# Cross attention's scores on row tiles of 32 rows, and engine loops written out

## The diff under test

Two things are changed. The keys lose their zeros: they are stored as 128 rows x 77 columns per group of 4 heads, and each head's scores are a matmul of its own, with 32 rows of qT as weights (32 x 128) and 77 columns of keys moving. The four heads of a group stand on four row tiles of TensorE and write four PSUM banks, bank h for head h of every group. The reads of VectorE follow the new order in PSUM; the clearing of the key block on GpSimd is gone, and the keys are copied in 4 instructions rather than 16. And every `Fori` in projections, cross attentions and MLP becomes a Python loop, so that each engine's program is straight-line code there. Self-attention is not touched.

```diff
@@ project_qkv, iterations: the same edit in cross_attention (run, sync) and in mlp (all five engines)
-            with eng.Fori(0, CHUNKS - 1) as it:
+            for it in range(0, CHUNKS - 1):
                 body(it, False)
             body(CHUNKS - 1, True)
...
@@ context_keys
-            pool.memset(kblk[:], 0.0).then_inc(zeroed, 1)
...
-            dve.wait_ge(zeroed, 1)
             for c in range(KC):
                 dve.wait_ge(filled, 2 * KC + c + 1)
-                for h in range(GROUP):
-                    r = slice(h * DH, (h + 1) * DH)
-                    out = kblk[r, :, c, h * CTX:(h + 1) * CTX]
-                    src = psum[r, c, 0:BATCH * CTX].rearrange("p (b n) -> p b n", b=BATCH)
...
+                out = keys[:, :, c, :]
+                src = psum[:, c, 0:BATCH * CTX].rearrange("p (b n) -> p b n", b=BATCH)
...
@@ cross_attention, TensorE, a tile's scores
                     for c in range(KC):
-                        last = pe.matmul(psum[:, S_BANK + c, 0:GW], qT[s][:, c, t * P:(t + 1) * P],
-                                         kblk[:, s, c, :], start=True, stop=True)
+                        for h in range(GROUP):
+                            r = slice(h * DH, (h + 1) * DH)
+                            last = pe.matmul(psum[:, S_BANK + h, c * CTX:(c + 1) * CTX], qT[s][r, c, t * P:(t + 1) * P],
+                                             keys[r, s, c, :], start=True, stop=True)
                     last.then_inc(scores_filled.sem, 1)
@@ cross_attention, VectorE
-                    scores = psum[:, S_BANK:S_BANK + KC, 0:GW].rearrange("p g (h n) -> p g h n", h=GROUP)
-                    by_head = row_max[:].rearrange("p (g h) -> p g h", g=KC)
+                    scores = psum[:, S_BANK:S_BANK + GROUP, 0:KC * CTX].rearrange("p h (g n) -> p h g n", g=KC)
+                    by_head = row_max[:].rearrange("p (g h) -> p h g", g=KC)
...
-                    dve.tensor_tensor(probs[i % 3][:].rearrange("p (g h) n -> p g h n", g=KC), scores,
-                                      by_head.unsqueeze(3).to_broadcast([P, KC, GROUP, CTX]),
+                    dve.tensor_tensor(probs[i % 3][:].rearrange("p (g h) n -> p h g n", g=KC), scores,
+                                      by_head.unsqueeze(3).to_broadcast([P, GROUP, KC, CTX]),
                                       ALU.subtract).then_inc(scores_emptied.sem, 1)
```

More of the change, by code:

```diff
@@ L774, in _, with context_keys @@
             scale_o(ALL_STEPS - 1)
-def context_keys(nc, const, name, ctx_d, wk_d, wv_d, norms, biases, kblk, values, jobs):
+def context_keys(nc, const, name, ctx_d, wk_d, wv_d, norms, biases, keys, values, jobs):
     ident, ones, minus_half, sp_alone, dve_alone = const
@@ L799, in context_keys @@
         psum = ctx.enter_context(nc.psum_tensor(f"{name}_psum", [P, BANKS, 512], F32))
-        loaded, zeroed, veps_made, rstd_made = sem("loaded"), sem("zeroed"), sem("veps_made"), sem("rstd_made")
+        loaded, veps_made, rstd_made = sem("loaded"), sem("veps_made"), sem("rstd_made")
         steps, normed, filled, emptied = sem("vector_steps"), sem("normed"), sem("filled"), sem("emptied")
@@ L861, in _ @@
             weights.make_lo(dve, 0)
-            dve.wait_ge(zeroed, 1)
             for c in range(KC):
                 dve.wait_ge(filled, 2 * KC + c + 1)
-                for h in range(GROUP):
-                    r = slice(h * DH, (h + 1) * DH)
-                    out = kblk[r, :, c, h * CTX:(h + 1) * CTX]
-                    src = psum[r, c, 0:BATCH * CTX].rearrange("p (b n) -> p b n", b=BATCH)
[L869 to L872, removed]
+                out = keys[:, :, c, :]
+                src = psum[:, c, 0:BATCH * CTX].rearrange("p (b n) -> p b n", b=BATCH)
+                if biases:
+                    dve.tensor_scalar(out, src, kbias[:, c:c + 1], None, ALU.add).then_inc(emptied, 1)
+                else:
+                    dve.tensor_copy(out, src).then_inc(emptied, 1)
             for b in range(BATCH):
@@ L882, in _ @@
             weights.ready(dve)
-            dve.wait_ge(emptied, 2 * KC + KC * GROUP + BATCH)
+            dve.wait_ge(emptied, 3 * KC + BATCH)
         @block.tensor
@@ L976, in cross_weights, with cross_attention @@
                for i, (n, d) in enumerate(sources.items())]
-def cross_attention(nc, const, name, first, x_d, out_d, oT_d, w, vectors, q_bias_d, kblk, values):
+def cross_attention(nc, const, name, first, x_d, out_d, oT_d, w, vectors, q_bias_d, keys, values):
     ident, ones, minus_half, sp_alone, dve_alone = const
-    GW = GROUP * CTX
     N = BATCH * TILES
@@ L1151, in _ @@
                     load_y(0, s)
-            with sp.Fori(0, CHUNKS - 1) as it:
+            for it in range(0, CHUNKS - 1):
                 body(it, False)
@@ L1497, in _ @@
             body(0, False)
-            with sp.Fori(1, N - 1) as it:
+            for it in range(1, N - 1):
                 body(it, False)
@@ L1515, in _ @@
             norm(0, 0, 0)
-            with pool.Fori(0, N - 1) as it:
+            for it in range(0, N - 1):
                 for s in SLOTS:
@@ L1573, in _ @@
             body(0, False)
-            with pe.Fori(1, N - 1) as it:
+            for it in range(1, N - 1):
                 body(it, False)
@@ L1604, in _ @@
             body(0, False)
-            with act.Fori(1, N - 1) as it:
+            for it in range(1, N - 1):
                 body(it, False)
@@ L1670, in _ @@
             body(0, False)
-            with dve.Fori(1, N - 1) as it:
+            for it in range(1, N - 1):
                 body(it, False)
@@ L1691, in two_layers @@
         with ExitStack() as held:
-            kblk = held.enter_context(nc.sbuf_tensor("kblk0", [P, BATCH * KC * GROUP * CTX + 96], F32))
-            kblk = kblk[:, 0:BATCH * KC * GROUP * CTX].rearrange("p (b c n) -> p b c n", b=BATCH, c=KC)
+            keys = held.enter_context(nc.sbuf_tensor("keys0", [P, BATCH * KC * CTX + 24], F32))
+            keys = keys[:, 0:BATCH * KC * CTX].rearrange("p (b c n) -> p b c n", b=BATCH, c=KC)
             values = held.enter_context(nc.sbuf_tensor("values0", [CTX, BATCH, D], F32))
@@ L1696, in two_layers @@
             context_keys(nc, const, "c", context, t["ca_wkT"], t["ca_wvT"],
-                         ((t["g_kca"], t["b_kca"]), (t["g_vca"], t["b_vca"])), None, kblk, values, jobs)
-            cross_attention(nc, const, "d", True, xn, after_cross, oT, w, (t["g_qca"], t["b_qca"]), None, kblk, values)
+                         ((t["g_kca"], t["b_kca"]), (t["g_vca"], t["b_vca"])), None, keys, values, jobs)
+            cross_attention(nc, const, "d", True, xn, after_cross, oT, w, (t["g_qca"], t["b_qca"]), None, keys, values)
         mlp(nc, const, after_cross, after_mlp, t["w1T"], t["w2T"], t["b1"], t["b2"], t["g_out"], t["b_out"])
         with ExitStack() as held:
-            kblk = held.enter_context(nc.sbuf_tensor("kblk1", [P, BATCH * KC * GROUP * CTX + 96], F32))
-            kblk = kblk[:, 0:BATCH * KC * GROUP * CTX].rearrange("p (b c n) -> p b c n", b=BATCH, c=KC)
+            keys = held.enter_context(nc.sbuf_tensor("keys1", [P, BATCH * KC * CTX + 24], F32))
+            keys = keys[:, 0:BATCH * KC * CTX].rearrange("p (b c n) -> p b c n", b=BATCH, c=KC)
             values = held.enter_context(nc.sbuf_tensor("values1", [CTX, BATCH, D], F32))
@@ L1705, in two_layers @@
             context_keys(nc, const, "f", context, t["l1_wkT"], t["l1_wvT"], None, (t["l1_bk"], t["l1_bv"]),
-                         kblk, values, jobs)
+                         keys, values, jobs)
             cross_attention(nc, const, "g", False, after_mlp, out, None, w,
-                            (t["l1_gain"], t["l1_bias"], t["l1_bo"]), t["l1_bq"], kblk, values)
+                            (t["l1_gain"], t["l1_bias"], t["l1_bo"]), t["l1_bq"], keys, values)
 def kernel(**inputs):
```

## What the kernel has to compute

```python
def _mha(q, k, v, wq, wk, wv, wo):
    q, k, v = q @ wq.T, k @ wk.T, v @ wv.T
    # split in H = 16 heads of dh = 32
    scores = jnp.einsum('bhqd,bhkd->bhqk', qh, kh) / jnp.sqrt(jnp.float32(dh))
    o = jnp.einsum('bhqk,bhkd->bhqd', jax.nn.softmax(scores, axis=-1), vh)
    return o.transpose(0, 2, 1, 3).reshape(b, lq, -1) @ wo.T

def layer0(q, k, v, ...):                      # k = v = the context
    q = _ln(q, g_sa, b_sa)
    q = q + _mha(q, q, q, sa_wq, sa_wk, sa_wv, sa_wo)
    q = _ln(q, g_qca, b_qca)
    k, v = _ln(k, g_kca, b_kca), _ln(v, g_vca, b_vca)
    q = q + _mha(q, k, v, ca_wq, ca_wk, ca_wv, ca_wo)
    h = _ln(q, g_out, b_out)
    return q + (relu(h @ ffn_w1.T + ffn_b1) @ ffn_w2.T + ffn_b2)     # 2048 hidden columns

def layer1(query, key_value, ...):             # key_value = the context
    Q, K, V = query @ Wq.T + bq, key_value @ Wk.T + bk, key_value @ Wv.T + bv
    # the same attention over 77 keys, 16 heads of 32
    x = context @ W_o.T + b_o + query
    return (x - mean(x)) / sqrt(var(x) + LN_EPS) * ln_gamma + ln_beta
```

## The kernel as it stood

| what | before |
|---|---|
| time, median of 3 runs | 4060.88 us |
| the profiled execution, its own time | 4057.84 us |
| its span in the profile | 4056.0 us |
| TensorE busy (PE) | 3742.9 us, 92% |
| TensorE weight loads (PEld, overlap PE) | 2383.5 us, 59% |
| VectorE busy (DVE) | 2445.6 us, 60% |
| ScalarE busy (ACT) | 1679.5 us, 41% |
| GpSimd busy (POOL) | 1798.6 us, 44% |

### Its profile

The page is one execution under the profiler, slowest core; times in us unless marked ns, Lnnn a source line. Parts: engine busy times, 40 slices in busy tenths (PEclk is TensorE's granted clock), DMA queues, the critical chain, the costliest instruction groups (busy, mean ns, idle before and its releaser), DMA issues. The chain is left out here.

```text
span 4056.0 us, 51312 instructions
## 1 busy us (share of the span) xinstructions
PE 3742.9 (92%) x20224; PEld 2383.5 (59%) x20224; DVE 2445.6 (60%) x2825; ACT 1679.5 (41%) x2905; POOL 1798.6 (44%) x493
## 2 busy tenths in 40 slices
PE   7996999999999999999998589887899999968887
PEld 6883444444444444444442467665788888856665
DVE  5546777777777777777772465663643344236666
ACT  2111666666666666666665133333211111113343
POOL 0002788778877887778777021121100000003333
PEclk9995999999999999999999799998999999989999
DMA  5545002020201202020000311101201000031111
GB/s 202 217 187 117 19 14 60 22 63 22 55 19 36 49 14 61 22 63 15 19 14 11 116 42 42 62 31 52 81 26 37 21 21 21 11 127 40 50 56 42
DMA packets 115659, 221.06 MB, mean 55 GB/s; under 512 B 5725, under 2 KB 22109, under 8 KB 112402
## 3 DMA queue, kind: packets, MB, share of 16 engines
q1 hardware_dynamic: 110962, 209.59, 16.7%
q10 hardware_dynamic: 4512, 8.91, 0.6%
HBM read 134.08 MB, written 83.89 MB: 54 GB/s over the span
## 5 line engine op out<-in xcount | busy, mean ns | idle before, releaser
L715 DVE TENSOR_REDUCE b_part_max<-b_psum 128x1 f32<-128x1024 f32 x1024 | 1205.9, 1219 | 486.5 <-PE b_psum L606 486.0
L701 ACT ACTIVATE b_probs<-b_psum 128x512 f32<-128x512 f32 x2048 | 1115.2, 595 | 702.4 <-PE b_psum L622 694.6
L540 POOL TENSOR_TENSOR b_added<-b_added,b_probs 128x2048 f32<-128x2048 f32 x288 | 1327.1, 4608 | 138.3 <-ACT b_probs L701 101.8
L622 PE MATMUL b_psum<-b_q_stack,b_k_stack 98*128 98x512 f32 x2048 | 769.2, 448 | 21.0 <-ACT b_probs L701 21.0
L622 PEld LDWEIGHTS b_psum<-b_q_stack,b_k_stack 98*128 98x128 f32 x2048 | 344.7, 188 | 627.9 <-ACT b_probs L701 418.6
L606 PE MATMUL b_psum<-b_k_stack,b_q_stack 96*128 96x512 f32 x2048 | 591.8, 408 | 32.6 <-DMA b_k_stack<-k_hi_scratch 26.3
L632 PE MATMUL b_psum<-b_probs,b_v 128*32 128x512 f32 x4096 | 545.8, 605 | 0.0
L606 PEld LDWEIGHTS b_psum<-b_k_stack,b_q_stack 96*128 96x128 f32 x2048 | 389.4, 194 | 157.3 <-DVE b_part_max L715 42.5
L1597 ACT ACTIVATE m_relu<-m_psum,m_b 128x512 f32<-128x512 f32 x128 | 88.1, 688 | 544.7 <-PE m_psum L114 538.3
L540 POOL TENSOR_TENSOR b_added<-b_probs 128x2048 f32<-128x2048 f32 x32 | 146.9, 4590 | 285.1 <-ACT b_probs L701 285.1
L1510 POOL TENSOR_TENSOR m_rstd<-m_veps,minus_half 128x4 f32<-128x4 f32 x8 | 11.5, 1440 | 574.8 <-DVE m_veps L1625 574.8
(11 more groups left out here) (209 smaller groups left out, 5251.5 us busy)
## 6 DMA issues: line engine op xcount, KB each, us to landing
b_q_stack<-q_hi_scratch SPq DMA_DIRECT2D x64, 256.0 KB, 4.4
b_k_stack<-k_hi_scratch SPq DMA_DIRECT2D x16, 1024.0 KB, 12.9
a_xin<-x ACTq DMA_DIRECT2D x8, 1024.0 KB, 9.4
xn_scratch<-a_xn SPq DMA_DIRECT2D x8, 1024.0 KB, 6.1
q_hi_scratch<-a_qThi SPq DMA_DIRECT2D x8, 1024.0 KB, 4.0
q_lo_scratch<-a_qTlo SPq DMA_DIRECT2D x8, 1024.0 KB, 6.1
k_hi_scratch<-a_kThi SPq DMA_DIRECT2D x8, 1024.0 KB, 4.2
k_lo_scratch<-a_kTlo SPq DMA_DIRECT2D x8, 1024.0 KB, 8.8
```

What stands on the lines that cost most here:

```text
L540: pool.tensor_tensor(total, first_term, probs[g % PBUF][:], ALU.add).then_inc(adds, 1)
L622: pe.matmul(psum[:, SCORE_BANKS + n % SB, :], kst[place(s)[1]][:, h, kt * P:(kt + 1) * P], qst[s % QBUF][:, h, :], start=True, stop=True). ...
L701: act.activation(probs[g % PBUF][:, h, :], psum[:, SCORE_BANKS + n % SB, :], ACT.Exp, scale=SCALE).then_inc(exped, 1)
L715: dve.tensor_reduce(part_max[s % 2][:, u // PARTS, u % PARTS:u % PARTS + 1], psum[:, first:first + WIDE, :].rearrange("p b n -> p (b n)"), ...
```

## Expected

The prediction took TensorE to bound the kernel where the change acts. From 4061 us it took 38 for the scores, 5 for the loops and 2 for the keys, giving 4016 us, range 3980 to 4056.

## Measured

Run time went down by 0.57%.

The changed kernel takes 4036.07 us, the median of 5 runs (4033.31 to 4038.54), against 4057.78 us for the kernel before in the same session: a ratio of 0.9943, 95% interval 0.9928 to 0.9958. That is 21.7 us less. The profiled execution took 4036.5 us, its span is 4034.7 us.

What follows compares the result with a forecast made beforehand.

Steps and rivals of the forecast that it cites:

- What bounds the stages: First cross attention and MLP: TensorE bounds the kernel, busy 180.88 of 200 us mid-stage (VectorE 123.33), 598.70 of 600 in MLP.
- The price of the scores: Cross-attention scores on row tiles: 1.0 to 1.3 us per tile instead of 2.2, about 64 us less over 64 tiles.
- feared serial weight loads: Row-tiled scores: loads of different row tiles do not overlap, 3.2 us per tile, 4118 us; slower in general given 0.11.
- How much of it stays: Transposes behind the scores already wait for VectorE to empty a bank; 60% of 64 us stays, 38 us.
- The loops: Written-out loops, all stages: constant waits replace computed ones and loop-edge pauses of up to 2.4 us; 5 us gained.
- The keys without zeros: Gaps between stages: keys without clearing and with 4 copies give perhaps 2 us.

## Looking back

### Why the prediction was right in direction and range, and high in its gain

The forecast was 4016 us with a range of 3980 to 4056; the kernel took 4036.07 us (4057.78 before), faster by 21.7 us where 45 were forecast.

**What bounds the stages: right.** TensorE was busy 422 of 475 us inside the first cross attention, and a shorter TensorE step did shorten the stage.

**The price of the scores: right.** The forecast took the product with the values as the model for row tiles (32 passes in 1.0 us) and expected 1.0 to 1.3 us per tile instead of 2.2. The trace has 1.06 us instead of 2.18, 72 us over 64 tiles. The feared serial weight loads, which would have made the kernel slower, did not come: 32 loads of 128 columns were busy 0.98 us together, with 0.18 us for a single one. The 25 ns a load from which that fear was worked out was an average over loads that already lay over each other (a single load of 32 columns lasts 0.11 us in the trace before). The Trainium skill, "TensorE: Matmul & The Clock Gate", section "The mechanism" of Part 3, says that weight loads overlap running matmuls when they go to different row groups; by that rule, the trace agrees.

**How much of it stays: the term that was mis-sized.** The forecast kept 60% of 64 us, 38 us, on the ground of waits behind the scores. The measured gain in the two stages is 10.6 + 6.2 = 16.8 us, 28% of the 60 us by which the score steps shrank there. Two costs of about equal size took the rest, and only the first was in the forecast, which gave it 26 us. The lower clock was put at nothing, and that is the larger part of the miss.

- *Waits of about 21 us.* The transposes of the probabilities need banks that VectorE empties, and VectorE's path from the scores' start to that point is as long as before (7.2 us before, 7.1 after, in a tile of the second stage). The wait there went from 0.35 to 1.31 us. With VectorE's row maximum left out of both kernels, this wait grew by half as much in the second stage, and the change brought 34.8 us instead of 21.7 (27.0 instead of 16.8 us in the two stages). In the first stage the wait is for the hand-over TensorE, ScalarE, VectorE, and did not care about the row maximum (it grew by 11.5 us with it and by 12.9 without).
- *Clock of about 19 us.* The granted clock of TensorE falls from 0.97 and 0.99 to 0.93 and 0.94 in the two stages; the time at 1.2 GHz grows from 84 to 148 us. In the kernel before, few such falls lie inside a chunk. In the changed kernel they come in pairs per chunk of the second stage, for instance from 3693 us on, behind tiles in which TensorE had paused 1.31 us twice, between transposes and matmuls of heads.

The test of both is the kernel in which five full-size matmuls were put behind each tile's row-tiled scores. They held TensorE for 81 us, and the kernel became only 32 us slower, at a time of 4064.58 us; the waits before the transposes fell to those of the wide scores or below, and the time at 1.2 GHz to 103 us, most of the way from 148 to 84. A second kernel, with wide scores made short by rounding to float32r (0.67 us a tile, no row tiles), lost two thirds of its 97 us in the same two ways and took 4024.26 us. So **the main cause of the measured outcome is that the score steps gave back 60 us of TensorE time, of which some 40 us went into waits for VectorE's unchanged path and into a lower TensorE clock.** The split is read from one execution of each kernel and is an estimate, good to a few microseconds at best. Waits and clock are not independent either, since a pause can precede a fall of the clock; no run here varies one and holds the other.

The Trainium skill, "TensorE: Matmul & The Clock Gate", section "What's actually happening" of Part 1, says that a gate lets TensorE run at half or full rate according to how busy it has been. The records agree, they show 0.5 and 1.0 only.

**The loops: size wrong, and not an addend.** The forecast gave 5 us to the written-out loops, from pauses of up to 2.4 us in the first cross attention that looked like loop edges. Those were waits for VectorE: with the loops written out a pause of 2.45 us is still 2.44 us long. Alone the loops brought nothing (4057.05 us, ratio 1.0002, 0.9992 to 1.0012). But without them the row tiles brought only 0.1% (4053.61 us, 0.9990, 0.9980 to 0.9999), where both together bring 0.57%. So the loops are worth nothing with wide scores and about 0.47%, 19 us, with row tiles. With row tiles in a hardware loop TensorE pauses 3.4 and 2.6 us behind the jump at two edges of the second stage, with a block of 16 KB of code loaded meanwhile, and 175 us are spent at 1.2 GHz instead of 148. Loops saved 33 code packets before (126 against 159) and save 1 now (170 against 171), and in two turns of the second cross attention the old loop loads no code packet where the longer one loads 18: its body is no longer held between the turns. The longer stages, pauses included (535.4 and 440.4 against 532.3 and 431.1 us), explain 12 us. The runs of that kernel scatter by 16 us, the profiled one (4047.38 us) lies 6 us under their median, and what the others lost more is open. The Trainium skill, "Runtime: NRT & Kernel Launch", section "Instruction fetch mechanics", says that a taken branch to code outside the loaded pages has to fetch it before going on. By that rule, the trace agrees, with 3.4 us at one edge.

**The keys without zeros: about right.** 2 us were forecast. From the last matmul of the MLP to the first of the second cross attention the kernel before takes 41.8 us and the changed one 39.5; over the eight kernels run here, one execution each, it is 41.3 to 41.8 with the old keys and 39.0 to 40.9 with the new ones, so the edit brings 0.4 to 2.8 us there. Ahead of the first cross attention it shows nothing: there kernels with the same keys differ by 2 us.

### What to carry to other kernels

Read what a shorter step is worth from the steps behind it: time how long the other engines need from the start of that step to the next bank or buffer that they hand back, and the gain ends where that path begins to show. Here 1.1 us less in front of an unchanged 7 us path on VectorE left 0.16 us in such a tile. Also look at TensorE's granted clock before and after, because taking matmul work from between transposes and short matmuls can cost clock in the steps that stay, and when a loop body grows, compare the packets of the instruction queue and look whether any are loaded inside the turns, since an edit that does nothing for the old body can be needed for the new one.

### What the runs showed of the hardware that was not expected

- 81 us of added full-size matmuls cost 32 us of time; the rest filled waits and bought back clock (148 to 103 us at 1.2 GHz).
- Thirty-two passes of 77 columns with weight loads of 32 x 128 on four row tiles take 1.06 us, almost what 32 passes of 128 columns with loads of 77 x 32 on four column tiles take (1.01 us), though they stream 40% fewer columns.
- A hardware loop that costs nothing with one body costs 0.47% with a longer one: 18 code packets instead of none in two turns, pauses of 3.4 and 2.6 us behind the jump, and 175 us at 1.2 GHz instead of 148.
